# A routed two-layer kernel: gates without unread products, the tile count behind the index, first-choice rows loaded first

## What was changed

The four `keep_busy` products between the last attention outputs and the last logits are gone. The expert number of each tile (`past`, `expert_f`, `expert_i`) is worked out after the index instead of ahead of the positions, and the reduction of the shares stands ahead of the wait for the row products. The rows of the first choice are loaded once all scatters but that of the last tile have landed, the second choice's after it; each half has its own semaphores, and VectorE adds the first choices of all four groups before the second choice of any.

```diff
-        Y_loaded = [sem(f"Y{g}_loaded") for g in range(NG)]
+        Y_loaded = [[sem(f"Y{c}{g}_loaded") for g in range(NG)] for c in range(TOP)]
...
-            for u in range(4):
-                sp.wait_ge(ey_stored[u], 16 * len(range(u, ET, 4)))
-            for g in range(NG):
-                for c in range(TOP):
-                    rows = expert_out[c * TOK:(c + 1) * TOK, :].rearrange("(p t) d -> p t d", p=P)
-                    sp.dma_start(Y[:, c, g * GT:(g + 1) * GT, :], rows[:, g * GT:(g + 1) * GT, :]).then_inc(Y_loaded[g], 16)
+            for c in range(TOP):
+                for u in range(4):
+                    tiles = len(range(u, ET, 4)) - (1 if c == 0 and u == (ET - 1) % 4 else 0)
+                    sp.wait_ge(ey_stored[u], 16 * tiles)
+                rows = expert_out[c * TOK:(c + 1) * TOK, :].rearrange("(p t) d -> p t d", p=P)
+                for g in range(NG):
+                    sp.dma_start(Y[:, c, g * GT:(g + 1) * GT, :], rows[:, g * GT:(g + 1) * GT, :]).then_inc(Y_loaded[c][g], 16)
...
-                act.wait_ge(Y_loaded[g], 16 * TOP)
+                act.wait_ge(Y_loaded[1][g], 16)
...
             step(tt(begins[:, :], ends[:, :], tiles_of[:, :], ALU.subtract))
-            step(tt(past[:, :, :], col(ord_s[:, 0:ET], NE - 1), row(ends[:, 0:NE - 1], ET), ALU.is_gt))
             settle()
             step(stt(place[:, :, :], col(begins[:, :], NT), float(P), place[:, :, :], ALU.mult, ALU.add))
-            step(nc.vector.tensor_reduce(expert_f[:, :], past[:, :, :], AX.X, ALU.add))
             settle()
             for c in range(TOP):
                 step(tt(chosen[:, c], pick[:, c], place[:, :, :].rearrange("p e t -> p t e"), ALU.mult))
-            nc.vector.tensor_copy(expert_i[:, :], expert_f[:, :]).then_inc(expert_ready, 1)
             settle()
...
+            step(tt(past[:, :, :], col(ord_s[:, 0:ET], NE - 1), row(ends[:, 0:NE - 1], ET), ALU.is_gt))
+            settle()
+            step(nc.vector.tensor_reduce(share[:, :], chosen[:, :, :, :].rearrange("p c t e -> p (c t) e"), AX.X, ALU.add))
             dve.wait_ge(rows_ready, 1)
-            settle()
             step(nc.vector.tensor_copy(rows_f[:, :], rows_b[:, 0:ET]))
-            step(nc.vector.tensor_reduce(share[:, :], chosen[:, :, :, :].rearrange("p c t e -> p (c t) e"), AX.X, ALU.add))
...
             nc.vector.nop().then_inc(index_ready, 1)
+            step(nc.vector.tensor_reduce(expert_f[:, :], past[:, :, :], AX.X, ALU.add))
+            settle()
+            nc.vector.tensor_copy(expert_i[:, :], expert_f[:, :]).then_inc(expert_ready, 1)
...
-                dve.wait_ge(Y_loaded[g], 16 * TOP)
+                dve.wait_ge(Y_loaded[0][g], 16)
                 for t in range(g * GT, (g + 1) * GT):
                     last = stt(X[:, t, :], Y[:, 0, t, :], share[:, t:t + 1], X[:, t, :], ALU.mult, ALU.add)
                 last.then_inc(x_first, 1)
+            for g in range(NG):
                 dve.wait_ge(x_first, g + 1)
                 dve.wait_ge(y_second, g + 1)
...
             outputs(NT - 1)
-            keep_busy(prbT_b[1][:, :], 1)
             logits(1, 2, 0)
             logits(1, 2, 1)
             turn_group(2, 2)
-            keep_busy(prbT_b[1][:, :], 1)
             logits(1, 2, 2)
-            keep_busy(prbT_b[1][:, :], 2)
             turn_group(2, 3)
             logits(1, 2, 3)
```

## The program it belongs to

```python
def _L1_ffn_ref(x, router_w, w1, w2):
    ...
    xf = x.reshape(-1, C)
    logits = jnp.einsum('nc,ec->ne', xf, router_w)
    probs = jax.nn.softmax(logits, axis=-1)
    top_w, top_i = jax.lax.top_k(probs, TOP_K)
    top_w = top_w / jnp.sum(top_w, axis=-1, keepdims=True)
    comb = jnp.einsum('nk,nke->ne', top_w, jax.nn.one_hot(top_i, E, dtype=xf.dtype))
    h = jax.nn.gelu(jnp.einsum('nc,ech->enh', xf, w1), approximate=False)
    y = jnp.einsum('enh,ehc->enc', h, w2)
    out = jnp.einsum('ne,enc->nc', comb, y)
    return out.reshape(B, T, C)
...
x = x + _L0_xattn_ref(_layernorm(x, axis=-1), ctx_1024, ...)
x = x + _L0_ffn_ref(_layernorm(x, axis=-1), ...)
x = x + _L1_xattn_ref(_layernorm(x, axis=-1), ctx_1024, ctx_1024, mask_1x1xSxS2_ik0, ...)
x = x + _L1_ffn_ref(_layernorm(x, axis=-1), ...)
```

## Baseline

| what | value |
|---|---|
| time, median of 3 runs | 400.65 us (400.42 to 401.44) |
| profiled execution, its own time | 402.56 us |
| profiled execution, its span | 400.8 us |
| mean granted TensorE clock over the span | 0.949 |
| busy: TensorE, VectorE, ScalarE, GpSimd | 329.7, 229.1, 181.3, 135.0 us |
| gathers (L589), 39 | mean 986 ns, the first at 283.09 us |
| scatters (L600), 39 | mean 1007 ns |
| loads of `expert_out`, 8 of 256 KB | median 5.3 us from issue to landing |
| granted clock at 262 to 264, 264 to 266 and 266 to 268 us | 1.00, 0.61, 0.50 |

### Profiler output for the unedited kernel

How to read it: one execution, slowest core, us unless ns; L and a number is a source line. 1 busy time by engine, 2 the same in 40 slices (tenths; PEclk the granted TensorE clock), 3 DMA queues, 4 the chain that set the end, 5 groups by cost and what they waited for, 6 DMA issues and landing times.

```text
span 400.8 us, 8140 instructions
## 1 busy us (share of the span) xinstructions
PE 329.7 (82%) x2737; PEld 239.1 (60%) x2737; DVE 229.1 (57%) x702; ACT 181.3 (45%) x361; POOL 135.0 (34%) x169
## 2 busy tenths in 40 slices
PE   1898989889999999999999998922899888787800
PEld 1556556547676676665566665612598777777700
DVE  2738599497855522458588998679243423332206
ACT  8245424532565555344677776125144333333305
POOL 4110120120464620312201011100577777777720
PEclk9999999999999999999999999865799999999965
DMA  7910000000130433549333300100121111212236
GB/s 202 375 47 2 0 0 2 1 0 2 39 81 0 110 90 97 167 114 307 96 86 97 97 30 28 53 0 2 33 55 46 49 50 48 51 44 50 46 92 228
DMA packets 27177, 29.25 MB, mean 73 GB/s; under 512 B 4961, under 2 KB 21543, under 8 KB 26754
## 3 DMA queue, kind: packets, MB, share of 16 engines
q1 hardware_dynamic: 24642, 24.08, 19.7%
q0 software_dynamic: 2496, 4.66, 4.4%
HBM read 21.38 MB, written 7.80 MB: 73 GB/s over the span
## 4 chain that ended last, share of the span: by engine, by line
PE 28%; issue 9%; POOL 8%; DVE 7%; DMA 5%; ACT 1%; POOLq 0%; SPq 0%; DVEq 0%; ACTq 0%
PE bank L1239 20%; POOL arena L589 5%; PE bank L1496 5%; POOL expert_out L600 3%; DMA expert_out<-arena,to_i 2%; PE bank L1514 2%; DMA arena<-normed,from_i 2%; DMA shared<-expert_out 1%; DVE X L1228 1%; PE bank L1348 1%; DVE X L1233 1%; DVE shared L1189 1%; PE bank L1520 0%; PE bank L1594 0%; DVE arena L1223 0%
## 5 line engine op out<-in xcount | busy, mean ns | idle before, releaser
L606 ACT ACTIVATE arena<-bank 128x128 f32<-128x128 f32 (+1 forms) x71 | 23.1, 353 | 71.7 <-PE bank L1594 42.8
L552 POOL TENSOR_SCALAR veps<-mv 128x4 f32<-128x4 f32 x16 | 4.0, 250 | 149.2 <-DVE mv L815 95.7
L589 POOL DMA_INDIRECT arena<-normed,from_i x39 | 38.5, 986 | 39.7 <-DVEq L1204 28.1
L600 POOL DMA_INDIRECT expert_out<-arena,to_i x39 | 39.3, 1007 | 11.9 <-issue 10.7
L1239 PE MATMUL bank<-arena 128*128 128x128 f32 x312 | 41.5, 276 | 0.0
L1239 PE MATMUL bank<-w_s,arena 128*128 x312 | 41.2, 275 | 0.0
L1239 PE MATMUL bank<-W,spec 128*128 128x128 f32 (+1 forms) x128 | 37.4, 435 | 1.8 <-ACT arena L606 1.8
L1223 DVE COPY arena<-bank 128x128 f32<-128x128 f32 x39 | 11.3, 291 | 48.0 <-DMA expert_out<-arena,to_i 35.4
L1239 PEld LDWEIGHTS bank<-w_s,arena 128*128 128x128 f32 x312 | 38.0, 192 | 0.1
L1239 PEld LDWEIGHTS bank<-arena 128*128 128x128 f32 x312 | 37.8, 191 | 0.0
L1239 PE MATMUL bank<-xT,up_s 128*128 128x512 f32 x72 | 37.7, 605 | 0.0
(11 more groups left out here) (209 smaller groups left out, 640.1 us busy)
## 6 DMA issues: line engine op xcount, KB each, us to landing
w_s<-in_w SPq DMA_DIRECT2D x2, 1024.0 KB, 5.4
shared<-expert_out SPq DMA_DIRECT2D x8, 256.0 KB, 5.3
stack<-w_s SPq DMA_DIRECT2D x8, 192.0 KB, 2.7
shared<-stack SPq DMA_DIRECT2D x16, 96.0 KB
stack<-arena SPq DMA_DIRECT2D x8, 192.0 KB, 4.4
arena<-stack SPq DMA_DIRECT2D x16, 96.0 KB
w_s<-in_w SPq DMA_DIRECT2D x2, 768.0 KB, 8.2
X<-in_x_t SPq DMA_DIRECT2D x4, 256.0 KB, 7.6
```

The lines of the kernel that those rows point to most:

```text
L589: nc.gpsimd.indirect_dma_start(ex[:, i % NX], None, normed[:, :], bass.IndirectOffsetOnAxis(ap=from_i[:, i:i + 1], axis=0)).then_inc(ex_lo ...
L600: nc.gpsimd.indirect_dma_start(expert_out[:, :], bass.IndirectOffsetOnAxis(ap=to_i[:, i:i + 1], axis=0), ey[:, i % 4], None, bounds_check= ...
L606: return nc.scalar.activation(dst, src, ACT.Copy)
```

## Timing with the edit

New time over old: 0.9943, so faster.

| | before | after |
|---|---|---|
| median of 8 launches each | 400.60 us | 398.86 us |
| lowest and highest | 400.19 and 401.44 us | 396.65 and 399.69 us |
| ratio of times, 95% interval | | 0.9943 (0.9926 to 0.9959) |
| profiled execution, its own time | 402.56 us | 396.65 us |
| its span | 400.8 us | 394.9 us |

The kernel became faster by about 0.6%, 1.7 us by the medians. These eight launches lie wider apart than the eight before, but that is no sure sign: 31 later launches of the kernel before lie between 399.74 and 403.19 us. The two traces differ by 5.9 us, three times as much: the execution profiled before was a long one of its kernel (402.56 against a median of 400.60 us), the one profiled after the fastest of its eight. So the pair of traces shows where the time moved, but not how much in the usual launch.

A forecast was written before the change was run, and what follows sets the result against it. The prediction took the path through GpSimd's 78 indirect transfers, without slack, to set the end. From 400.65 us it took 0.4 (gates), 1.1 (index) and 1.0 us (tail), giving about 398.1 us, range 396.0 to 400.3 us.

The forecast's parts named there:

- the gates' term: Last attention outputs to last gate maximum: removing four unread products was forecast to give -0.4 us, two cases held about equally likely.
- The index, forecast at -1.1 us: Chain to the first gather: comparison, reduction and small cast leave, 0.8 us; the shares' reduction moves into a wait, 0.3 us.
- The loop's lack of slack: First gather to last scatter: GpSimd issues 78 indirect transfers without slack, so an earlier start moves the end by as much.
- The tile count, now behind the index: After the index: the count was forecast to cost nothing, since the first gather takes over 3 us to land.
- The tail, forecast at -1.0 us: After the last scatter: eight loads begin 1.3 us earlier, the last sum comes about 1.2 us earlier, less 0.2 us.
- crowded output stores: End of the tail: closer output stores were forecast to give back 0.2 us of the last sum's 1.2 us.
- two cases: Gates: maximum 1.5 to 2.3 us earlier without the products, or about 1 us later at 1.2 GHz; about equally likely.
- the gates' low case: Gates: if the clock stays at 1.2 GHz, two turnings and three logit blocks take almost twice as long, maximum about 1 us later.

## Afterwards

### Why the prediction was right, and where it was not

The whole gain of 1.7 us (0.6%) comes from two places: the index, which is VectorE's work from the last gate maximum to the first gather, and the tail, from the last scatter to the last sum. Each is 1.0 us shorter in the traces. Leaving the unread products out of the gates gave about nothing in the usual launch, because TensorE's clock then fell earlier. With the four unread products put back, and index and tail new, the kernel took 398.80 us, as the whole change did (398.86 us, and 398.88 us when taken again); with the products alone removed it took 400.49 us, against 400.63 us before. The forecast was 398.1 us in a range of 396.0 to 400.3 us. It lay 0.8 us below the median; 0.3 us of that is the gates' term, and the rest is less than these launches can tell apart.

**The index, forecast at -1.1 us, was right in mechanism and size.** The comparison and the reduction that number each tile's expert stood on VectorE's chain to the positions, and the shares' reduction behind the wait for the products. From the last gate maximum to the first gather passed 20.71 us in the trace before, 20.73 us with the old order put back and 19.68 to 19.69 us in all five traces with the new order: 1.0 us. In the traces before and after, 0.69 us of it lies between the starts of `begins` and `chosen`, where the comparison and the reduction stood (1.22 and 0.53 us; forecast 0.8 us less), and 0.33 us between those of `rows_f` and `from_i`, where the shares' reduction stood (1.07 and 0.74 us; forecast 0.3 us less). The tile count, now behind the index, held up nothing: from the first gather to the last scatter passed 100.2 us before and after, and 100.0 to 100.5 us in all eight traces. In the medians this 1 us shows only in one pair (400.49 us with the gates alone, 399.39 us with gates and index) and almost not in the other (399.04 us with the old index in the new kernel, 398.86 us without), as launches of one kernel lie up to 4 us apart.

**The loop's lack of slack was right.** GpSimd issues 78 indirect transfers in those 100.2 us, about 1.3 us each, so each microsecond saved ahead of the first gather arrives at the last scatter.

**The tail, forecast at -1.0 us, was right in sum, and less so in its parts.** From the last scatter to the last sum three traces with the old tail took 14.04, 14.64 and 14.99 us, five with the new 13.13 to 13.82 us, 1.0 us less by the means. I forecast 1.2 us, less 0.2 us for crowded output stores. The stores gave nothing back: from the last sum to the end 3.4 us before (397.37 to 400.8) and 3.5 us after (391.44 to 394.9). The sum held although one part was wrong: the forecast had all eight loads begin 1.3 us earlier. Only the four of the first choices do; the second choices still wait for the last scatter, and the first of them took 0.8 us longer to land (5.47 against 4.70 us in the pair of traces), so that ScalarE started on them 8.25 us after the last scatter where it had been 7.33 us. What gained is the work behind that start: VectorE no longer does four scaled additions ahead of each sum, ScalarE's sixteen scalings (4.78 us together) set the pace, and from ScalarE's start to the last sum 4.88 us passed instead of 6.71 us. That is 1.8 us won and 0.9 us lost. By the medians the tail is less sure: with the old tail put back the kernel took 399.39 us, only 0.5 us more, while added to the kernel with only the gates changed the new tail brought 1.5 us (400.49 to 399.04 us).

**The gates, forecast at -0.4 us as an even mean of two cases (the last maximum 1.5 to 2.3 us earlier at a full clock, 1 us later at 1.2 GHz), gave -0.1 us by the medians** (ratio 0.9981, interval 0.9961 to 1.0002). That the clock decides was right. The sizes of the two cases and their shares were not. Where the clock held until 255 us or later (three traces), the last maximum came 8.8 to 9.3 us after the third group's normalisation, against 10.6 us with all products and a full clock: 1.3 to 1.8 us less, at and below the lower end of my 1.5 to 2.3 us. Where it fell at 253.1 to 253.2 us (two traces), it came after 10.3 us: 0.2 us earlier than with the products, not 1 us later. The products cost about what the low clock costs: without them two logit blocks take 1.85 instead of 1.03 us, 1.6 us together; with them TensorE spends 1.96 us ahead of the fourth turning on numbers that nobody reads. And a low mean clock (0.948 or less) was the commoner case: nine launches of twelve with the products alone removed (median 400.76 us, the three others 398.7 to 398.9 us), and nine of fourteen with the whole change (median 399.0 us, the five others 398.1 us).

**The step that failed** is a reading behind the gates' low case. I took the dip of the clock at 250 to 254 us in the trace before (0.60) for the usual course of that kernel, and built the low case, 1 us later than in that trace, on it. That execution was 2 us slower than the median of its kernel, and its mean granted clock of 0.949 lies below that of all 48 other launches of the kernel whose clock is on record (0.952 at least). With all products in place another trace shows 1.00 in the same stretch and 1.7 us less in the gates (10.56 against 12.24 us). How often the kernel before has such a fall in its gates stays open, as only one launch of it was traced. The pair of traces, 5.9 us apart, overstates the change threefold; this fall is 1.7 us of it.

The Trainium skill, page "TensorE: Matmul & The Clock Gate", Part 1, says that the window over which TensorE's activity is watched is free-running, so that the moment at which the clock changes differs between runs of the same kernel. The traces here agree: in five traces with the same program up to the end of the gates, none with unread products there, the clock fell at 253.1 to 253.2 us in two and between 255 and 257 us in three, and the gates' stretch was 10.34 us in the two and 8.8 to 9.3 us in the three.

What stays open: whether filling the waits pays. With two unread products placed where TensorE waits for a copy, the kernel took 398.37 us beside 398.88 us without, with overlapping intervals. Nor does the clock explain all of the spread: with all products back the clock was 0.960 to 0.962 in every launch, and the times still lay between 397.23 and 399.67 us.

### What to carry to other kernels

Judge a filler product by two sizes from the rows: its own time on the path, and what the low clock would add to the real work that it covers. Here they were close: by the gates' stretches 1.3 to 1.8 us for the products and 1.1 to 1.5 us for the low clock. So removing the products alone changed the median by next to nothing: three launches of twelve, those with the highest mean clock, took 398.7 to 398.9 us against a median of 400.63 us before, and the other nine gained nothing (median 400.76 us). Before such a size is taken from a trace, compare that execution's own time with the median of its kernel, and look for a clock fall that other launches need not have. Work that is not needed for the first gather belongs behind it, when the loop that follows has no slack.

### What the runs showed of the hardware

The clock fell to 1.2 GHz while TensorE was far from idle: with the products alone removed it was busy 2.83 of 3 us in the stretch in which the fall came, much of it with matmuls of 8 columns (1.85 us for sixteen of them), and its single waits were below 1 us. It then stayed low for some 27 us, through the index, until about 280.3 us (granted clock 0.64 in 276 to 282 us, 1.00 in 282 to 288 us), when TensorE was in the three unread products behind the row product.

Among 31 launches of the kernel before, those with a mean clock of 0.952 to 0.955 and of 0.958 to 0.959 took nearly the same time (medians 400.4 and 400.7 us), while in four of the kernels without all four products the time fell clearly as the clock rose (correlation -0.81 to -0.94 over 6 to 12 launches), though in the one with the old tail it hardly did (-0.40 over 10). One reading is that a launch's mean clock tells its time only where the low stretch holds TensorE work that others wait for; no run here tests it.
